# Graph layer with nucleus attention: both steps defer the second row maximum of a pair, the first one goes ahead of the row check, and the search is started row tile by row tile

## What was changed

Four edits.

- In step 0 the max of the odd tile of the next pair but one (2q+5) moves from behind the probes to between the two collects of the following pair, as step 1 has it already. In both steps the max of its even tile (2q+4) moves ahead of check and keep.
- ACT starts the search of a tile by itself ("lift_from" per tile), and runs the even tile's first lift ahead of the odd tile's exponentials. In step 1 this calls `place` twice for a pair, on one column each, where it was called once on two columns.
- At the end of step 1 the flips of the last two tiles are no longer all hosted in one product: those of tile 14 stay there, at later places; those of tile 15 go into the mix of tile 14.
- `place` and the places of flips are rewritten to allow for that.

```diff
@@ -54,7 +54,7 @@
 FLIP_AT = ((1, 3, 5, 7, 9, 11, 12, 13), (0, 1, 2, 3, 6, 7, 8, 9))
 LOGITS_AT = (15, 11)
 LAST_FLIP_AT = (1, 4, 7, 10)
-CLOSING_FLIP_AT = (5, 7, 9, 10, 12, 13, 14, 15)
+CLOSING_FLIP_AT = (11, 12, 13, 14)
 
 FIRST_BETWEEN = ((1, 1, 3, 0), (0, 0, 1, 3))
 LOGITS_INSIDE = ({5: 1, 12: 2}, {8: 3})
@@ -65,7 +65,7 @@
 
 PLACES = ((0, 0, 6), (0, 0, 8))
 H2_FIRST = 6
-DEFERRED = (False, True)
+DEFERRED = (True, True)
 
 EARLY_STATS = 10
 OUT_PARTS = ((0, NT // 2 - 1), (NT // 2 - 1, NT - 2), (NT - 2, NT - 1), (NT - 1, NT))
@@ -135,7 +135,8 @@
                 tasks += [("next_gk", q) for q in range(NQ - 1)]
         elif a == NT - 4:
             tasks += now[:1] + mixes + [("flip", NT - 2), ("flip", NT - 1)] + now[1:]
-            HOSTED[(step,) + now[1]] = [NT - 2, NT - 1]
+            HOSTED[(step,) + now[1]] = [NT - 2]
+            HOSTED[(step, "mix", NT - 2)] = [NT - 1]
         else:
             tasks += now[:1] + mixes + now[1:]
     assert not side and (step or not turned)
@@ -167,14 +168,19 @@
         if kind == "flip" and t % 2 == 0:
             tasks += lifts
             lifts = []
+        if kind == "logits" and t % 2 and t > 1:
+            tasks += lifts
+            lifts = []
         tasks.append((kind, t))
         if kind == "logits" and t == 1 and step:
             tasks.append(("lift_from", 0))
+        if kind == "logits" and t > 1:
+            tasks.append(("lift_from", t))
+            lifts.append(("lift", t, 0))
         if kind == "logits" and t % 2 and t > 1:
             q = t // 2
-            tasks.append(("lift_from", q))
             for k in range(LIFTS[step][q]):
-                lifts += [("lift", t - 1, k), ("lift", t, k), ("steer", q, k)]
+                lifts += [("lift", t - 1, k), ("lift", t, k)] * (k > 0) + [("steer", q, k)]
     return tasks
 
 
@@ -213,8 +219,7 @@
         ahead = close(coarse_units(q + 1, coarse, lifts[q + 1])) if q + 1 < pairs else []
         more = q + 2 < pairs
         before, check, after = PLACES[step]
-        units += ahead[:before] + [("check", q), ("keep", q)]
-        units += [("max", 2 * q + 4)] * more + ahead[before:check]
+        units += ahead[:before] + [("max", 2 * q + 4)] * more + [("check", q), ("keep", q)] + ahead[before:check]
         if step == 0:
             units += [("rowsum", t) for t in SUMMED[q]]
         if step and q == pairs - 2:
@@ -655,16 +660,16 @@
                 act.wait_ge(act_done, negative)
                 nc.scalar.activation(tA[:, i, :], tA[:, i, :], ACT.Exp, scale=-1.0).then_inc(ee_set, 1)
 
-            def place(q):
-
-
-
-                two = slice(2 * q, 2 * q + 2)
-                act.wait_ge(top_mean_set, q + 1)
+            def place(first, end):
+
+
+
+                two = slice(first, end)
+                act.wait_ge(top_mean_set, end)
                 logs = done.on(nc.scalar.activation(logz[:, two], Zs[:, two], ACT.Ln, scale=1.0 / N))
                 done.on(copy(aim[:, two], Zs[:, two], 2 * P_NUC))
                 act.wait_ge(act_done, logs)
-                for i in (2 * q, 2 * q + 1):
+                for i in range(first, end):
                     one = slice(i, i + 1)
                     n = done.on(nc.scalar.activation(spread2[:, one], logz[:, one], ACT.Relu, bias=top_mean[:, one]))
                 done.on(nc.scalar.activation(nlogz[:, two], logz[:, two], ACT.Copy, bias=LOG_SHIFT - LOG_TOP,
@@ -680,20 +685,20 @@
                 n = done.on(nc.scalar.activation(bend[:, two], spread1[:, two], ACT.Square, bias=knobs[:, 1:2],
                                                  scale=LOG_BEND ** 0.5))
                 act.wait_ge(act_done, halves)
-                for k in range(3) if q == 0 else (2,):
+                for k in range(3) if first == 0 else (2,):
                     done.on(nc.scalar.activation(grow[:, k, two], half_log[:, two], ACT.Exp, scale=0.5 ** (k + 1)))
                     done.on(nc.scalar.activation(shrink[:, k, two], half_log[:, two], ACT.Exp, scale=-(0.5 ** (k + 1))))
                 act.wait_ge(act_done, n)
-                for i in (2 * q, 2 * q + 1):
+                for i in range(first, end):
                     one = slice(i, i + 1)
                     n = done.on(nc.scalar.activation(below[:, one], bend[:, one], ACT.Relu, bias=nlogz[:, one],
                                                      scale=-1.0))
                 act.wait_ge(act_done, n)
-                first = nc.scalar.activation(guess[:, two], below[:, two], ACT.Exp, scale=-1.0)
-                if q == 0:
-                    first.then_inc(lift_set, 1)
+                aimed = nc.scalar.activation(guess[:, two], below[:, two], ACT.Exp, scale=-1.0)
+                if first == 0:
+                    aimed.then_inc(lift_set, 1)
                     return 0
-                act.wait_ge(act_done, done.on(first))
+                act.wait_ge(act_done, done.on(aimed))
                 return done.on(copy(nth[:, two], guess[:, two], -math.exp(-LOG_TOP)))
 
             act.wait_ge(tr_full, TR_A1 + 1)
@@ -730,15 +735,17 @@
                     kind, t = task[0], task[1]
                     if kind in ("lift_from", "lift", "steer"):
                         two = slice(2 * t, 2 * t + 2)
+                        one = slice(t, t + 1)
                         if kind == "lift_from" and step:
-                            act.wait_ge(l_free, NT + 2 * t + 2)
+                            end = max(t + 1, 2)
+                            act.wait_ge(l_free, NT + end)
                             if t == 0:
                                 act.wait_ge(knobs_set, 3)
-                            moved = place(t)
+                            moved = place(t, end)
                         elif kind == "lift_from":
-                            act.wait_ge(l_free, step * NT + 2 * t + 2)
-                            done.on(copy(aim[:, two], Zs[:, two], 2 * P_NUC))
-                            moved = done.on(copy(nth[:, two], Zs[:, two], -FIRST_END * FIRST_RATIO[0]))
+                            act.wait_ge(l_free, step * NT + t + 1)
+                            done.on(copy(aim[:, one], Zs[:, one], 2 * P_NUC))
+                            moved = done.on(copy(nth[:, one], Zs[:, one], -FIRST_END * FIRST_RATIO[0]))
                         if kind == "lift":
 
                             e = E[:, t % SLOTS, :]
@@ -984,11 +991,10 @@
                                             start=j == 0, stop=j == NT - 1)
                     if j == NT - 1:
                         last.then_inc(pr_full, 1)
-                    places = CLOSING_FLIP_AT if step and flips[:1] == [(NT - 2, 0)] else FLIP_AT[step]
-                    if len(flips) == 8 and j in places:
+                    closing = step and flips[:1] == [(NT - 2, 0)]
+                    places = FLIP_AT[step] if len(flips) == 8 else CLOSING_FLIP_AT if closing else LAST_FLIP_AT
+                    if flips and j in places:
                         flip_quarter(step, *flips[places.index(j)])
-                    if len(flips) == 4 and j in LAST_FLIP_AT:
-                        flip_quarter(step, *flips[LAST_FLIP_AT.index(j)])
                     if j in GUESTS.get((step,) + task, {}):
                         logits(step, GUESTS[(step,) + task][j])
                     if len(flips) == 8 and j == LOGITS_AT[step] and flips[4][0] + SLOTS < NT:
@@ -1328,12 +1334,12 @@
                         if step and i == 1:
                             dve.wait_ge(means_set, 1)
                             link(nc.vector.reduce_sum(nmean[:], row_means[:], axis=AX))
-                        if step and i % 2:
-
-                            pair = slice(i - 1, i + 1)
+                        if step and i:
+
+                            new = slice(0 if i == 1 else i, i + 1)
                             dve.wait_ge(max_set, g + 1)
-                            nc.vector.tensor_tensor(out=top_mean[:, pair], in0=nmean[:, pair], in1=nmax[:, pair],
-                                                    op=ALU.subtract).then_inc(top_mean_set, 1)
+                            nc.vector.tensor_tensor(out=top_mean[:, new], in0=nmean[:, new], in1=nmax[:, new],
+                                                    op=ALU.subtract).then_inc(top_mean_set, 2 if i == 1 else 1)
                     if kind == "begin":
                         dve.wait_ge(l_free, step * NT + 2 * i + 2)
                         done.on(nc.vector.tensor_scalar(out=Ts[:, two], in0=Zs[:, two], scalar1=P_NUC, scalar2=None,
```

## The program it belongs to

```python
for s in range(2):
    logits = (Xa @ W1) @ W2 @ (Xa @ W3).T          # 2048 x 2048
    # sort each row, cumulate its softmax, keep the entries up to 0.9
    A = softmax(where(keep, logits, -inf))
    Xf, Xb, Xa = Rf @ Xf, Rb @ Xb, A @ Xa
    Z += Xf @ U1[s] + Xb @ U2[s] + Xa @ U3[s]
Y = layernorm(X + Z) * gamma + beta
```

## The kernel as it stood

| | before |
|---|---|
| median time (lowest to highest of 3) | 1079.03 us (1077.94 to 1079.92) |
| the profiled execution: its time, its span | 1073.84 us, 1072.1 us |
| PE busy | 974.6 us (91%) |
| DVE busy | 899.3 us (84%) |
| ACT busy | 653.2 us (61%) |
| chain that ended last, by engine | DVE 44%, PE 38%, ACT 11%, issue 5% |
| mean granted TensorE clock | 0.968 |

### Profiler output for the unedited kernel

The page is one execution under the profiler, slowest core; times in us unless marked ns, Lnnn a source line. Parts: engine busy times, 40 slices in busy tenths (PEclk is TensorE's granted clock), DMA queues, the critical chain, the costliest instruction groups (busy, mean ns, idle before and its releaser), DMA issues.

```text
span 1072.1 us, 12690 instructions
## 1 busy us (share of the span) xinstructions
PE 974.6 (91%) x3847; PEld 650.7 (61%) x3847; DVE 899.3 (84%) x2793; ACT 653.2 (61%) x1356; POOL 136.8 (13%) x139
## 2 busy tenths in 40 slices
PE   5899998999999789897889999898989998999987
PEld 4777785787676557474656654346465555646555
DVE  5899996698969898999899107999989899999986
ACT  5646786284678686776762323926585958668401
POOL 0000000110221011102012001110210211021302
PEclk9899999999999899998989989899999998999999
DMA  9422321242010101010101003211111010111102
GB/s 306 178 81 108 127 79 49 109 140 103 34 68 12 40 2 40 0 40 1 40 1 39 1 1 123 79 39 40 40 39 40 6 74 0 40 40 40 39 1 79
DMA packets 14871, 62.13 MB, mean 58 GB/s; under 512 B 2000, under 2 KB 8400, under 8 KB 8400
## 3 DMA queue, kind: packets, MB, share of 16 engines
q1 hardware_dynamic: 14800, 61.30, 15.7%
HBM read 57.10 MB, written 4.19 MB: 57 GB/s over the span
## 4 chain that ended last, share of the span: by engine, by line
DVE 44%; PE 38%; ACT 11%; issue 5%; DMA 1%; DVEq 1%; SPq 0%; ACTq 0%
PE banks L983 22%; DVE arena L1440 7%; DVE mbuf L1354 6%; DVE mbuf L1434 5%; PE banks L1005 4%; PE banks L1019 3%; DVE arena L1224 3%; DVE arena L1552 3%; DVE junk L1361 3%; PE banks L973 3%; PE banks L1100 3%; DVE arena L1228 2%; DVE nmax L1326 2%; ACT lifted L749 2%; ACT lifted L746 2%
## 5 line engine op out<-in xcount | busy, mean ns | idle before, releaser
L983 PE MATMUL banks<-arena 128*128 128x256 f32 (+1 forms) x1024 | 357.4, 500 | 11.4 <-ACT arena L576 6.6
L983 PEld LDWEIGHTS banks<-arena 128*128 128x128 f32 x1024 | 192.4, 195 | 128.3 <-issue 115.0
L983 PE MATMUL banks<-Xn,arena 128*128 128x257 f32 (+1 forms) x1024 | 242.6, 385 | 0.7 <-ACT arena L576 0.7
L983 PEld LDWEIGHTS banks<-Xn,arena 128*128 128x128 f32 x1024 | 190.4, 193 | 35.5 <-issue 10.9
L576 ACT ACTIVATE arena<-banks 128x512 f32<-128x512 f32 (+3 forms) x206 | 104.7, 527 | 126.2 <-PE banks L1005 86.6
L561 POOL TENSOR_TENSOR Xb<-Xb,arena 128x256 f32<-128x256 f32 x94 | 93.1, 990 | 567.1 <-ACT arena L576 475.8
L1326 DVE TENSOR_REDUCE nmax<-banks 128x1 f32<-128x2048 f32 x32 | 73.0, 2281 | 77.6 <-PE banks L1019 77.6
L836 ACT ACTIVATE arena<-banks,nmax 128x2048 f32<-128x2048 f32 x32 | 62.9, 1966 | 122.1 <-DVE nmax L1326 122.1
L1354 DVE SCALAR_TENSOR_TENSOR mbuf<-arena,th 128x2048 uint8<-128x2048 f32 x56 | 132.2, 2397 | 0.8
L1036 PE MATMUL banks<-arena 128*128 128x257 f32 x512 | 116.1, 386 | 9.4 <-DVE arena L1228 9.4
L1440 DVE MAX8 arena<-mbuf 128x8 f32<-128x64 f32 (+1 forms) x768 | 120.6, 237 | 2.2
(11 more groups left out here) (181 smaller groups left out, 993.8 us busy)
## 6 DMA issues: line engine op xcount, KB each, us to landing
arena<-in_adj SPq DMA_DIRECT2D x48, 1024.0 KB, 4.8
Xb<-in_x SPq DMA_DIRECT2D x4, 512.0 KB, 7.0
x_scratch<-Xb SPq DMA_DIRECT2D x1, 2048.0 KB, 6.9
Xn<-x_scratch SPq DMA_DIRECT2D x1, 2048.0 KB, 10.8
out<-Xb SPq DMA_DIRECT2D x2, 896.0 KB, 4.7
U12s<-in_L_gnn_U SPq DMA_DIRECT2D x4, 256.0 KB, 9.5
U3s<-in_L_gnn_U SPq DMA_DIRECT2D x2, 256.0 KB, 8.8
arena<-in_L_gnn_W SPq DMA_DIRECT2D x1, 256.0 KB, 4.7
```

Of the source, the lines that this page charges most:

```text
L983: last = nc.tensor.matmul(pr[:, n % 2, 0:width], panel[:, j * P:(j + 1) * P], right[:, j, 0:width], start=j == 0, stop=j == NT - 1)
```

## On the chip

The kernel now needs 2.4% less time.

The kernel takes 1052.09 us (median of 4 runs, 1049.4 to 1054.49), against 1078.49 us (4 runs) before: ratio 0.9758, 95% interval 0.9725 to 0.9791. It is faster, by 26.4 us. The profiled execution took 1049.4 us with a span of 1047.6 us, 24.5 us less than the 1072.1 us of before.

The account below looks back on a forecast made before the run. The prediction took a per-pair loop through DVE, PE and ACT, with DVE nearly full, to bound both steps. It summed 15 (step 0) + 3 (step 1) + 4 (end) = 22 us to 1057 us, range 1043 to 1073.

Parts of the forecast that it names:

- Step 0: DVE waits 2.5 us at the odd maximum, and deferred, that maximum finds its logits ready: Step 0, odd maximum: DVE stands 2.50 us for the odd logits; deferred behind one collect, the maximum finds them ready.
- Step 0: the early lift, which was given no price here: ACT's early lift of the even tile: named only in step 1, as making up for the second `place`; no size given.
- Step 0: the even maximum ahead of the keep covers the read of the check, up to 0.9 us a pair: Step 0, before the keep: the 2.27 us even maximum covers the read of the check, up to 0.9 us a pair.
- Step 0: the size, 15 us: Step 0: DVE's round falls by about 3.4 us, over six pairs 20 us, of which 15 us is expected.
- Step 1: 5 us for the read of the check, less the later keep and the second `place`: 3 us: Step 1: about 0.9 us for six pairs, 5 us; the keep 1.4 us later and `place` count against it; 3 us left.
- The end: 4 us: End of step 1: PE fills its 4.54 us idle before tile 14's keep with matmuls; tile 15's flips lie in a mix.
- The other side: PE, not DVE, sets the round, and a later keep adds 1.4 us in each of 12 pairs: Both steps: PE-bound rounds cost 17 us, the end gives nothing back, 1096 us; slower by over 0.2% given 0.10.

## Afterwards

### Why the prediction came out as it did, point by point

The forecast was 1057 us, 22 us less, as 15 us in step 0, 3 us in step 1 and 4 us at the end. The kernel took 1052.09 us against 1078.49 us, 26.4 us less. The range of 1043 to 1073 us holds it. The places of the gain were right; how steps 0 and 1 come by it was only half seen, and that their sizes came out near is in part luck. (In the traces the three parts give 16.7, 5.3 and 5.8 us, 27.7 us together; the stretch ahead of them, which no edit touches, took 3.3 us more after than before.)

**The main cause** is a pair of edits in step 0: the odd tile's maximum deferred on VectorE (DVE), and the even tile's first lift (a pass of the threshold search) run early on ScalarE (ACT). With these two alone the kernel took 1058.99 us against 1077.86 us before, 18.9 us of the gain (13 to 21 us by the 95% interval). In the trace the stretch from the first to the last keep (DVE's masking of a tile) of step 0 fell from 336.3 to 319.0 us (316.4 us in another trace with the same lists in this step). Half of these 17.3 us is waiting: DVE idles 29.9 us there instead of 38.5 us. The other half is that the same DVE instructions take 289.1 us instead of 297.9 us, since fewer of them run into one of GpSimd's (last section).

Neither edit was seen to pay without the other. With the deferral alone the kernel took 1081.96 us, 0.3% slower than before. DVE's waits at the odd maximum, 1.15 to 5.47 us in each of six pairs, 17.4 us in all, went away and came back as waits of 3.6 to 9.3 us, 32.4 us in all, at the begin of the next search, where DVE needs ACT's threshold; its instructions got 8.9 us shorter here too, and that pays for most of the difference. With all of the change but the early lift the kernel took 1076.91 us, with 35.5 us of such waits; with all of it but the deferral, 1081.37 us. (The early lift with nothing beside it was not run.)

**Step 0: DVE waits 2.5 us at the odd maximum, and deferred, that maximum finds its logits ready.** Right: five of the six deferred maxima wait for nothing, the sixth 2.86 us.

**Step 0: the early lift, which was given no price here.** This step failed. The prediction set the early lift only against the second start of the search (`place`) in step 1. A maximum that is taken later makes the exponentials behind it later, and on ACT all lifts of the pair stood behind them. In a steady pair of the kernel before, the last steer (ACT's step that sets the threshold) ended at 454.63 us of the span and DVE's begin came at 458.35 us, 3.7 us of room. The deferral puts one collect, 7.0 us, in front of the odd maximum and takes the wait of 2.5 us away, so the exponentials come about 4.5 us later; and the begin comes 2.5 us earlier: 4.5 + 2.5 - 3.7 = 3.3 us short, against 3.56 to 3.84 us measured in three steady pairs. The early lift puts 4 us of work into the time in which ACT stands for the odd maximum (4.62 us in one pair with the deferral alone). Undoing it in the kernel after costs 24.8 us.

**Step 0: the even maximum ahead of the keep covers the read of the check, up to 0.9 us a pair.** The read (DVE loads into a register whether a row lost a candidate) is covered, but the gain is nil: with the even maximum behind the keep again the kernel took 1052.45 us, as with it ahead. Two things were left out. In the first two pairs the even logits are not there yet, and the keep stands behind a maximum that waits 2.17 and 3.50 us. And in later pairs DVE, which saves the read and so comes earlier, waits 1.3 us for ACT at the begin.

**Step 0: the size, 15 us.** From the first maximum of step 0 to that of step 1 it is 440.6 us before and 424.0 us after, 16.7 us. That is the sum of 3.2 us lost up to the first keep, 20.8 us won between the keeps, and 0.9 us lost behind them. That 15 us came near is luck in part. The forecast counted waits only, 3.4 us in each of six pairs; DVE's idle time between the keeps fell by 11.2 us (38.5 to 27.3 us). Its busy time, of which the forecast said nothing, fell by 9.6 us (297.9 to 288.3 us). Of this 2.3 us is a maximum that now stands ahead of the first keep, and most of the rest is GpSimd again. A steady pair fell from 47.4 to 50.1 us to 43.5 to 44.8 us, by 4.4 us on average; but the first and the last pair grew, by 2.4 and 2.3 us. And in one steady pair TensorE (PE) no longer idles 4.25 us for the keep, as it did before, nor runs its first flips (the transposes of a kept tile) behind that at half speed, at a granted clock of 0.50 from 404.1 to 406.7 us against 1.00 from 408.2 to 412.0 us.

**Step 1: 5 us for the read of the check, less the later keep and the second `place`: 3 us.** The sign was right, and the source was not: the read was mis-sized. From the first maximum of the step to the last keep it is 5.3 us less, and the waits in front of the keeps in it fell by 1.1 us only (6.8 to 5.6 us). In step 1 a small subtraction that needs the maximum stands between it and the keep, and 0.69 to 1.0 us stay bare behind that in each of six pairs, where in step 0, without the subtraction, nothing does. One keep of the kernel after in step 1:

```profile
828.46 2.27 DVE L1332 TENSOR_REDUCE nmax<-banks 128x1 f32<-128x2048 f32 x1
830.76 0.16 DVE L1341 TENSOR_TENSOR top_mean<-nmean,nmax 128x1 f32<-128x1 f32 x1
831.61 2.35 DVE L1558 SCALAR_TENSOR_TENSOR arena<-arena,yt 128x2048 f32<-128x2048 f32 x1 [0.69 <-issue]
```

(That the subtraction is the reason was not tested by itself.) The rest is mostly other waits of DVE: 1.4 us less for ACT's threshold, and 2.2 us less for logits, of which 1.7 us fall where TensorE's granted clock differs by itself (last section). The even maximum ahead of the keep gives 5.3 us between the first and the last keep and takes back 2.3 us before the first one. The cost of the second `place` does not show in the time: with only the deferral and the early lift in, the stretch between the keeps of step 1 is 331.6 us against 331.2 us before.

**The end: 4 us.** Mis-sized only: 5.8 us in the trace, 4.9 us when this part alone is undone (1056.97 us). To the 4.54 us of idle time that were counted come the matmuls behind it, which ran at about half speed: the granted clock was 0.51 from 1038.6 to 1042.0 us and 1.00 from 1042.4 to 1044.1 us.

**The other side: PE, not DVE, sets the round, and a later keep adds 1.4 us in each of 12 pairs.** It falls: PE's waits for the keep went from 35.0 us down to 18.2 us. But it is not without ground. With the odd maximum put back where it was and everything else as after, the kernel took 1081.37 us: then, by the order of the lists, the round does go through PE, the even maximum lies in it, and PE waits 49.1 us for keeps.

### What to carry to other kernels

When a wait is moved out of an engine's way by taking a step later, look at everything that stands behind that step on the other engines' lists: here the lifts behind the exponentials made 32.4 us of new waits for 17.4 us of old ones, until one of them was moved ahead. Compare an engine's busy time too, and not only its waits: half of what the two edits gave in step 0 came from the same instructions running faster. Undo the parts one by one and also run them alone, since parts that only pay together look like nothing when run alone, and like everything when undone. A filler in a short gap is only free if its own input is there in every round: here the first two pairs lacked it.

### What the runs showed of the hardware

A keep of VectorE that starts while GpSimd runs takes longer. In the kernel before, two keeps of one pair on DVE, and the GpSimd instruction between them:

```profile
401.70 2.35 DVE L1552 SCALAR_TENSOR_TENSOR arena<-arena,yt 128x2048 f32<-128x2048 f32 x1 [0.89 <-DVE lost_any L1530]
...
403.98 2.81 DVE L1552 SCALAR_TENSOR_TENSOR arena<-arena,yt 128x2048 f32<-128x2048 f32 x1
```

```profile
402.84 1.80 POOL L561 TENSOR_TENSOR Xb<-Xb,arena 128x256 f32<-128x256 f32 x1 [4.58 <-ACT arena L576]
```

The second keep starts 1.14 us into GpSimd's instruction and takes 2.81 us; the first starts alone and takes 2.35 us. In all 32 keeps of this kernel's trace, every one that starts during a GpSimd instruction takes 2.75 to 2.81 us, and every other one 2.34 or 2.35 us. GpSimd's side is stretched as well: its instruction here, which starts during the first keep, takes 1.80 us, and the shortest of the same kind 0.72 us. How much a keep loses follows what is left of GpSimd's instruction: in the kernel after, with 0.39 us left, a keep takes 2.54 us. Maxima, which read PSUM and have no second input, do not lose: seven start during a GpSimd instruction and take 2.27 or 2.28 us, as the others (2.27 to 2.29 us).

Later in the same pair small operations on two columns are stretched too, while GpSimd is busy from 439.75 and from 446.25 us:

```profile
440.12 0.56 DVE L1367 TENSOR_TENSOR cs<-Ms,Ts 128x2 f32<-128x2 f32 x1
...
446.30 0.69 DVE L1517 TENSOR_TENSOR lost<-eighth,yt 128x2 f32<-128x2 f32 x1
```

The same two lines take 0.16 us elsewhere. In that pair five DVE instructions are longer by 2.3 us in sum; in the kernel after two are, by 0.9 us. Counted over step 0 from the first to the last keep, 37 DVE instructions before are over 0.1 us longer than the median of their kind (same operation, names and shape, over the eight traces), by 15.7 us together; with the deferral alone it is 16, by 6.8 us, with deferral and early lift 17, by 7.3 us, and in the kernel after 22, by 8.9 us. Every one of them overlaps a GpSimd instruction. So 8.4 of the 8.8 us by which DVE's busy time fell with the two edits are these, and the deferral alone has them too. The prediction had no such term. That the deferral will always move DVE's short two-input operations out of GpSimd's way is not shown: with the deferral undone in the kernel after, 30 instructions lose 13.1 us. The Trainium skill, page "SBUF — State Buffer", section "SBUF: two separate sides", has VectorE and GpSimd share a port pair that is locked for a whole instruction by whichever starts first, also for a VectorE instruction with two inputs in SBUF against a GpSimd instruction that reads SBUF. The keeps have two such inputs, GpSimd's additions read SBUF, and the times above agree with it.

TensorE's granted clock also moved time that no edit touched. From the first to the second maximum of step 1 PE is busy throughout in both kernels; it took 14.20 us at a mean granted clock of 0.76 of full speed before, and 12.53 us at 0.86 after (means between the clock's two levels, 1.2 and 2.4 GHz):

```profile
629.78:643.98 14.20, 14.20 (x53) 8.28 (x54) 2.29 (x2) 2.35 (x4) 0.00 (x0) 0.76 0.00 1
```

```profile
616.41:628.94 12.53, 12.53 (x53) 7.05 (x54) 2.29 (x1) 2.24 (x4) 0.00 (x0) 0.86 0.01 1
```

(The columns are the stretch, its us, the busy us of PE, PEld, DVE, ACT and POOL with their instructions, the granted clock, and DMA.) The kernel after with the deferral undone took 14.18 us at 0.76, with the early lift undone 12.54 us at 0.86. So 1.7 us of the step-1 figures can be the clock.
